# Turning a head's mixed rows behind the second half of the next head's convolution

## The edit

TensorE turns the mixed rows of head `t - 1` behind `conv(t, 1)`, where it did so between the halves. VectorE adds them to the residual at the start of the step after, around the first product, and takes the moments there. The last head's step keeps the old order. ScalarE copies the variance of a pair in the odd step behind the one where it did before. The waits on the shared bank are set for the new order.

```diff
@@ ScalarE, the steps @@
                         act.activation(left[:, :], full_s[:, :], ACT.Copy, bias=float(CAP),
                                        scale=-float(P)).then_inc(s_left, 1)
-                    if is_pair((t - 2) // 2):
-                        var2((t - 2) // 2)
                 else:
                     if t + 4 < H:
                         stats(t + 4)
+                    if is_pair((t - 3) // 2):
+                        var2((t - 3) // 2)
@@ VectorE, make_base @@
-                after(dve, s_mixps, h)
+                after(dve, s_mixps, h if h == H - 1 else h - 1)
@@ VectorE, the steps @@
             for t in range(H):
+                if t >= 2:
+                    add_base(t - 2)
                 scale_by_c(t, 0)
+                if t >= 2:
+                    moments(t - 2)
                 sum_i(t, 0)
-                if t >= 1:
+                if t >= 2:
+                    moments_end(t - 2)
+                if t == H - 1:
                     add_base(t - 1)
                     moments(t - 1)
                 make_base(t)
-                if t >= 1:
+                if t == H - 1:
                     moments_end(t - 1)
@@ TensorE, mix_rows @@
-                after(pe, s_base, h + 1)
+                pe.wait_ge(s_base, h + 2 if h < H - 2 else h + 1)
@@ TensorE, the steps @@
                 if t == H - 1:
                     rank((t - 5) // 2)
                     transpose_first_x()
-                mix_rows(t - 1)
+                    mix_rows(t - 1)
...
                     early_expert = [expert_of(n) for n in range(EARLY)]
+                else:
+                    mix_rows(t - 1)
                 if t % 2 == 1 and is_pair((t - 3) // 2):
                     transpose_rows((t - 3) // 2)
```

## What the kernel has to compute

```python
x = x + xattn(layernorm(x), k, fside, ctx, ctx, 8)   # x, ctx: (16, 128, 256), k: (16, 256)
x = x + ffn(layernorm(x), w_gate, w1, w3, w2)        # 8 experts, the best 2 of each row
# xattn, for each of 16 heads with 8 channels: v from layernorm(x), c from ctx
kv[i, j] = v[i] * c[j]                               # 8 x 8 products of rows of 256
y[i, j]  = causal_conv(kv[i, j], k[head]) + kv[i, j] * skip[i]
out[j]   = sum_i y[i, j] * c[i]
```

## Where the time went without the edit

| | before |
|---|---|
| median of 3 runs | 351.21 us (350.45 to 351.31) |
| profiled execution | 352.85 us |
| its span | 351.1 us |
| mean granted TensorE clock | 0.989 of full |
| PE busy | 329.7 us (94%) |
| DVE busy | 216.3 us (62%) |
| POOL busy | 176.8 us (50%) |
| ACT busy | 143.0 us (41%) |
| DVE busy, 60 to 70 us | 9.76 of 10 us |
| POOL busy, 60 to 70 us | 9.50 of 10 us |
| TensorE clock, 100 to 110 us | 0.83 of full |

### Profiler output for the unedited kernel

One profiled execution on the slowest core, in us unless ns is written; L12 is line 12 of the kernel. 1 busy time (PEld: TensorE's weight loads), 2 busy tenths in 40 slices (PEclk: granted clock), 3 DMA queues, 4 the chain that ended last, 5 costly groups with the idle time before them and its releaser, 6 DMA issues.

```text
span 351.1 us, 6415 instructions
## 1 busy us (share of the span) xinstructions
PE 329.7 (94%) x1495; PEld 236.1 (67%) x1496; DVE 216.3 (62%) x521; ACT 143.0 (41%) x384; POOL 176.8 (50%) x153
## 2 busy tenths in 40 slices
PE   7999999999889999887999999999999999999980
PEld 7454555545445555565888888888888888888860
DVE  5889999999998995775787234334324323432420
ACT  3466666747634227366552322322322232232220
POOL 5878588979998917643223323313322332332331
PEclk9999999999989999999999999999999999999997
DMA  5667878999967313742332333233133223213000
GB/s 174 155 132 215 258 227 208 278 283 312 327 238 240 92 46 122 220 73 45 55 62 35 59 60 47 40 60 58 27 60 59 36 44 60 48 33 60 4 0 0
DMA packets 37896, 39.99 MB, mean 114 GB/s; under 512 B 5360, under 2 KB 32752, under 8 KB 37872
## 3 DMA queue, kind: packets, MB, share of 16 engines
q1 hardware_dynamic: 29712, 30.36, 30.3%
q0 software_dynamic: 7152, 8.43, 14.5%
q10 hardware_dynamic: 1008, 0.92, 0.9%
HBM read 26.14 MB, written 16.56 MB: 122 GB/s over the span
## 4 chain that ended last, share of the span: by engine, by line
PE 67%; DVE 17%; issue 9%; ACT 2%; DMA 2%; POOLq 1%; DVEq 0%; POOL 0%; ACTq 0%
PE conv_ps L1238 27%; PE conv_ps L1108 9%; PE rank_ps L1285 8%; PE gate_ps L1285 8%; DVE z L804 8%; PE mix_ps L1274 4%; PE vc_ps L1156 2%; DVE mixT L810 2%; PE conv_ps L1216 2%; DVE mix_ps L832 1%; DVE xn L820 1%; ACT W13h L317 1%; PE conv_ps L1285 1%; PE gate_ps L1134 1%; DMA xr<-in_x_dram 1%
## 5 line engine op out<-in xcount | busy, mean ns | idle before, releaser
L533 POOL DMA_INDIRECT out_dram<-ys,idx x39 | 61.6, 1579 | 135.6 <-ACT ys L725 126.0
L1108 PE MATMUL conv_ps<-kv,toep 128*128 128x512 f32 x192 | 89.1, 607 | 0.1
L1025 DVE COPY gT<-mix_ps 128x512 f32<-128x512 f32 x35 | 24.2, 691 | 92.4 <-PE mix_ps L1274 92.4
L1238 PE MATMUL conv_ps<-W13h,xTh 128*128 (+1 forms) x140 | 63.9, 457 | 1.6 <-DVE xTl L1010 1.6
L480 POOL TENSOR_TENSOR kv<-vcT 128x1024 f32<-128x1024 f32 x30 | 58.5, 1962 | 9.0 <-PE conv_ps L1108 7.6
L1108 PEld LDWEIGHTS conv_ps<-kv,toep 128*128 128x128 f32 x192 | 35.3, 193 | 35.9 <-issue 35.5
L1238 PE MATMUL conv_ps<-W13h,xTl 128*128 (+1 forms) x140 | 55.2, 394 | 0.0
L1238 PE MATMUL conv_ps<-W13l,xTh 128*128 (+1 forms) x140 | 55.0, 393 | 0.0
L804 DVE TENSOR_TENSOR z<-conv_ps,vcT 128x1024 f32<-128x1024 f32 x32 | 38.9, 1217 | 2.5 <-PE conv_ps L1108 2.3
L810 DVE TENSOR_REDUCE mixT<-z 128x128 f32<-128x1024 f32 x32 | 39.0, 1220 | 1.1
L497 POOL DMA_INDIRECT regions<-rows,dest x32 | 31.7, 990 | 8.4 <-issue 7.4
(11 more groups left out here) (176 smaller groups left out, 458.7 us busy)
## 6 DMA issues: line engine op xcount, KB each, us to landing
W<-in_L_ffn_w_dram SPq DMA_DIRECT2D x24, 512.0 KB, 6.1
xin<-regions SPq DMA_DIRECT2D x39, 129.0 KB, 2.5
kpad<-in_L_xattn_k_dram SPq DMA_DIRECT2D x16, 128.0 KB, 3.8
toep<-kpad SPq DMA_DIRECT2D x16, 128.0 KB, 3.7
out_dram<-xn SPq DMA_DIRECT2D x16, 128.0 KB, 4.4
xr<-in_x_dram SPq DMA_DIRECT2D x14, 128.0 KB, 4.4
cr<-in_ctx_dram SPq DMA_DIRECT2D x14, 128.0 KB, 4.3
regions<-filler SPq DMA_DIRECT2D x12, 129.0 KB, 3.4
```

What stands on the lines that cost most here:

```text
L533: pool.indirect_dma_start(out=out_rows, out_offset=bass.IndirectOffsetOnAxis(ap=idx[q4][:, :], axis=0), in_=ys[q][:, :], in_offset=None, b ...
L1025: dve.tensor_copy(gT[:, q].rearrange("p m t -> p (m t)"), g).then_inc(s_gT, 1)
L1108: mm = pe.matmul(conv_ps[m][:, c * 512:(c + 1) * 512], toep[:, h % 3, (m - n) * P:(m - n + 1) * P], kv[:, h % 2, n].rearrange("p b j i -> ...
L1238: mm = pe.matmul(bank, x_part[:, r, m, :], w_part, start=(m == 0 and w_part is high and x_part is xTh), stop=(m == LB - 1 and x_part is xTl))
```

## Forecast, written ahead of the run

VectorE was taken to bound the kernel until about 128 us. A net 1.2 us a pair over six pairs, 7 us, less 1 for a vanished wait, less 2 for early pairs, made 4 us slower: 355 us, range 347.5 to 361.

## Measured

Run time went up by 3.4%.

The changed kernel takes 362.95 us (median of 6 runs, 362.15 to 363.48), the kernel before 350.79 us (6 runs, 350.45 to 351.31): the ratio is 1.0342, 95% interval 1.0324 to 1.036. It is 12 us slower; 355 us with a range to 361 was forecast.

A forecast was written before the change was run, and what follows sets the result against it.

The forecast's parts named there:

- VectorE bounds the first third, and its work stays the same: From the start to about 128 us VectorE is 95 to 98% busy in most windows; its work is only reordered.
- 0.2 us a head is gained by parting dependent operations: On VectorE, two couples of dependent operations per head are parted, 0.1 us each: 2.8 us gained over 14 heads.
- 1 us is gained where VectorE waited for head 12's second half, behind a turning that waited for its sums: VectorE's single 0.98 us wait for a convolution standing behind a turning should go, gaining 1 us.
- The variance is late, the transposes come at 6.1 us and the next half holds VectorE back by 1.0 us a pair: Transposes come at 6.1 us, not 5.0; the next convolution half ends at 8.3, VectorE wants it at 7.3.
- The sum: The prediction's adding up of gains and losses, ending at 4 us slower.
- 0.6 us behind it in the even head's second half, none in the odd's: A further 0.6 us stall, as transposes, skip product and logits stand ahead of the second convolution half.
- 1.2 us a pair: Net loss per pair of heads: 1.6 us more and 0.4 less, 7 us over six pairs.
- less the 1 us above, less 2 for early pairs where little routing is in the loop: Taken off the 7 us loss: 1 us for VectorE's vanished convolution wait, 2 us for early pairs with little routing.
- the two credits: The 1 us for VectorE's vanished convolution wait and the 2 us for early pairs, both taken off the loss.

## Afterwards

### Why the prediction was wrong

The change made the kernel 12.2 us slower (362.95 against 350.79 us), and the main cause is the later variance. With nothing changed in the kernel before but when the moments are taken and the variance copied, it took 362.76 us against 350.95, 11.8 us more. The way is shown by the trace of that kernel: rows normalised with the late variance come to TensorE up to 1.7 us after it wants them, 10.1 us in 7 waits; the next convolution half stands behind their transposes, and VectorE, which bounds this part, waits for it, 6.2 us ahead of the first halves of even heads. A pair of heads takes 15.9 us there, in the changed kernel 16.0 to 16.1, in the kernel before 14.6 to 14.7. Not all of the 11.8 us is the changed kernel's own loss: 3.3 us of it come behind the last head's second product (in the changed kernel 0.7), among them four matmuls at 1.2 GHz that took 3.67 us and not 1.98.

A second wait costs 7.7 to 8.8 us when it stands alone: the skip product has to wait for the addition that now opens VectorE's step. With rows normalised by old moments, so that nothing waits for the late variance, the changed kernel still took 359.76 us, 8.8 more than the kernel before; with the addition one operation earlier as well it took 352.08 us.

Point by point:

- **VectorE bounds the first third, and its work stays the same:** right of the kernel before. It is busy for 216.3 us before and 216.6 after; in the changed kernel it waits, and is busy for 8.74 of 10 us where it was for 9.76.
- **0.2 us a head is gained by parting dependent operations:** right in mechanism. Where both waits were taken away, with a third couple parted too, a pair of heads took 14.2 and 14.1 us in two places where the kernel before takes 14.6 and 14.7. But VectorE waited it away in the changed kernel.
- **1 us is gained where VectorE waited for head 12's second half, behind a turning that waited for its sums:** the wait is gone, but its cause was read wrongly. TensorE did stand idle for 1.23 us for the sums; then its clock fell to 1.2 GHz. At full clock the half would have ended at about 104.4 us (an estimate: it began at 100.68 us, and such a half takes 3.68), and VectorE was ready for it only at 105.1. An execution without the dip has nothing to gain here. The profiled one took 352.85 us, the median is 350.79; whether others have the dip isn't known.
- **The variance is late, the transposes come at 6.1 us and the next half holds VectorE back by 1.0 us a pair:** right in mechanism and in place. In head 7 they came 6.05 us behind the start of the addition. Those waits are 0.4 to 0.9 us, 3.9 in all for six pairs: mis-sized, since the other waits had already made VectorE later. (The sum gave the first half 1.7 us. The trace of before has 1.88, and in the changed kernel VectorE began 1.92 us behind its start.)
- **0.6 us behind it in the even head's second half, none in the odd's:** half wrong. The 0.6 us is right for the late variance: with it alone the second halves of heads 4, 6 and 8 wait 0.58 to 0.59 us, and from head 5 on those of odd heads wait nothing. In the changed kernel those of even heads wait 3.0 us in all, and those of odd heads 3.0 as well, 0.33 us in most. The odd heads' is the skip product's wait for the addition; the sum put it at nothing.
- **1.2 us a pair:** near. The trace has 1.5 us from head 5 to 7 and 1.35 from 7 to 9.
- **"less the 1 us above, less 2 for early pairs where little routing is in the loop": this is the step that failed.** The early pairs lose too, and more: from head 2 to head 4 the kernel falls 2.3 us behind, where a later pair costs 1.35 to 1.5, and up to head 5 it is already 2.6 us late. Heads 2 and 3 have no routing on VectorE, and wait 0.83 us each ahead of their second halves; with the addition one operation earlier head 2 doesn't wait and head 3 waits 0.49 us, so this is the skip product's wait again. Head 4 waits 0.93 us ahead of its first half for the late rows. Fewer operations in the loop mean less cover, not less loss: the two credits, 3 us together, should have been nothing. With the 3.0 us of odd heads' waits put at nothing they are about 6 of the 8.2 us between the 4 us forecast and the 12.2 measured (an estimate from the waits in the trace).
- **What the sum left out:** the last head, whose step now holds the additions and moments of two heads on VectorE (its second product is another 1.2 us late); 0.6 us at the start of the expert part, where TensorE waits for ScalarE; and 1.9 us of VectorE over the steps of heads 10 to 12, where operations of the table of experts ran into GpSimd (below).

An account from head 2's first product to head 15's second, in which the changed kernel falls 8.7 us behind: waits for the convolution 9.8 us against 1.0, so 8.8 more; the table's operations 1.9 more; one head's statistics and aggregate more in this stretch, about 0.5; 13 heads with 0.2 us less, 2.6 less. That is 8.6; the 0.2 us a head is the forecast's own figure. Of the rest of the 12.2 us, 0.7 lie behind head 15, and 2.9 are the distance of the two profiled executions from their medians, which no trace takes apart.

It isn't settled by how many ways the late variance holds the kernel back. With the transposes behind the next first half, the kernel with the late variance alone took 358.48 us against 352.07, 6.4 us more, and TensorE waited 5.2 us for the normalised input of later heads.

### What to carry to other kernels

An operation moved half a step later in a software pipeline is free only if the whole way back to the bounding engine has slack; here the rows were there 1.6 to 1.9 us ahead of TensorE's need in heads 3, 5, 7 and 13 of the kernel before, but the power came 3.4 to 3.5 us later in these steps, and in head 9 TensorE already sat idle for 0.28 us. So count the slack in every kind of step, not in one. Look for instructions that serve two chains at once, as the power here serves a late and an early normalisation: what delays one operand delays both. When two new waits end at the same instruction, taking away one shows little (0.6 and 3.2 us of 12), and only both together show what they cost (10.9 us). A time alone doesn't say where it was lost: with the late variance alone the kernel took as long as with the whole change, but lost part of it behind the loop. And before a gain is read from a single odd wait in one profile, compare that execution's time with the median: it may not be there in the others.

### What the runs showed of the hardware

Tiny operations of VectorE waited for GpSimd to finish. The shift `full_s`, of 8 integers, takes 0.55 us in the trace before and 1.55 us in the changed kernel, and ends in both just behind GpSimd's products, here in the changed kernel at 93.57 us, the products at 93.52:

```profile
92.02 1.55 DVE L888 TENSOR_SCALAR full_s<-cnt_a 1x8 int32<-1x8 int32 x1
```

```profile
89.66 3.86 POOL L480 TENSOR_TENSOR kv<-vcT 128x1024 f32<-128x1024 f32 x2
```

The same holds for the changed kernel with rows normalised by old moments (90.39 against 90.34 us), and for that with the addition one operation earlier as well (87.67 against 87.63), and for `tile_row` of 4 elements, 0.12 us before and 1.55 after, which ended at 111.16 us, GpSimd's products at 111.12. The Trainium skill, SBUF — State Buffer, "Who interferes with whom", has it that VectorE's second port pair is GpSimd's, held for a whole instruction, and that a `tensor_scalar` in a two-port mode or an instruction with two inputs in SBUF contends for it. The traces agree for `tile_row`, which has two inputs in SBUF; in which mode the shift ran no trace shows. The large products `z`, which have one input in SBUF and one in PSUM, stay at 1.21 to 1.23 us beside the same products of GpSimd.

The clock: a second convolution half takes 3.68 us at 2.4 GHz and took 5.38 at 1.2 GHz. Inside the loop or just behind it, the clock fell in four of the eight traces: behind an idle time of TensorE of 1.23 us in the kernel before, of 1.90 in the changed kernel with old moments, of 1.39 and 0.63 with the late variance alone, and twice of 1.07 in the changed kernel with the addition and the transposes moved. Small matmuls stood between the idle time and the slow ones. Three more idle times of 1.07 us in that last trace led to no fall, nor did 2.15 and 1.69 us in the changed kernel.
